# A gated cross-attention block: two ScalarE copies of unit 7 change places

### What is the reference?

```python
qh = split(layernorm(x) @ Wq.T + bq)        # 16 x 112 x 256, 16 heads of 16
kh = vh = split(ctx @ Wq.T + bq)            # 16 x 375 x 256
scores = where(mask == 0, -1e9, qh @ kh.T / sqrt(16))
a = softmax(scores) @ vh                    # heads joined again: 16 x 112 x 256
x = x + tanh(g_xattn) * (a @ Wo.T + bo)
y = layernorm(x)
q_y, q_rhs = round(y / y_scale), round(rhs / rhs_scale)      # int8, scales from the largest absolute value
x = x + tanh(g_ffn) * ((q_y @ q_rhs) * y_scale * rhs_scale)
```

### What was edited?

In unit 7, for the periods that have both, ScalarE's instruction order becomes exponential, `k_high`, `attn_copy`; it was exponential, `attn_copy`, `k_high`. Nothing else differs.

```diff
                     if u == 6 and has(t + 2):
                         v_copy(t + 2, 2)
+                    if u == 7 and has(t + 3):
+                        k_high(t + 3, 0)
                     if u == 7 and has(t - 1) and t < NB:
                         attn_copy(t - 1)
-                    if u == 7 and has(t + 3):
-                        k_high(t + 3, 0)
                     if u == 8 and has(t + 1):
                         max_copy(t + 1, 0)
```

### Where does the old version spend its time?

The page is one execution under the profiler, slowest core; times in us unless marked ns, Lnnn a source line. Parts: engine busy times, 40 slices in busy tenths (PEclk is TensorE's granted clock), DMA queues, the critical chain, the costliest instruction groups (busy, mean ns, idle before and its releaser), DMA issues.

```text
span 294.5 us, 9688 instructions
## 1 busy us (share of the span) xinstructions
PE 269.0 (91%) x3269; PEld 192.4 (65%) x3269; DVE 231.8 (79%) x797; ACT 188.9 (64%) x458; POOL 174.5 (59%) x425
## 2 busy tenths in 40 slices
PE   8596889999999999999999999999999999998831
PEld 7353566767777677767776766777777767766620
DVE  5749576877979897989888897979897979986453
ACT  9633468656666676767676766666675757657510
POOL 2566544745757676758586775667676757544230
PEclk9779999999999999999999999999999999999995
DMA  7667957952545455463645444545455433500101
GB/s 225 169 182 202 226 137 221 232 142 58 134 125 152 129 148 149 111 184 106 185 113 162 126 118 127 154 113 153 130 145 149 114 101 109 138 1 3 34 1 33
DMA packets 37537, 38.59 MB, mean 131 GB/s; under 512 B 17280, under 2 KB 35056, under 8 KB 37488
## 3 DMA queue, kind: packets, MB, share of 16 engines
q1 hardware_dynamic: 37488, 37.97, 47.5%
HBM read 11.57 MB, written 1.84 MB: 46 GB/s over the span
## 4 chain that ended last, share of the span: by engine, by line
PE 59%; issue 8%; DVE 8%; DMA 6%; SPq 6%; POOL 5%; ACT 5%; POOLq 0%; ACTq 0%; DVEq 0%
PE job_ps L359 19%; PE o_ps L359 11%; PE st_ps L359 11%; PE rows_ps L359 10%; SPq L284 4%; DVE masked_scores L733 3%; PE job_ps L372 3%; DMA q_stack<-m_t 3%; DMA bo_row<-bo_in 2%; ACT p_t L566 2%; PE job_ps L400 2%; ACT k_part L581 1%; DMA x_sb<-x_in 1%; PE job_ps L421 1%; SPq L272 1%
## 5 line engine op out<-in xcount | busy, mean ns | idle before, releaser
L733 DVE CUSTOM_DVE_ANT_0 masked_scores<-rows_ps,penalty 112x375 bf16<-112x375 f32 x256 | 131.4, 544 | 30.2 <-PE rows_ps L359 29.6
L566 ACT ACTIVATE p_t<-st_ps 128x448 f32<-128x448 f32 (+1 forms) x192 | 103.5, 542 | 38.9 <-PE st_ps L359 38.4
L359 PE MATMUL rows_ps<-k_stack,q_stack 96*112 96x375 bf16 x256 | 76.3, 338 | 1.9 <-DVE row_max L733 1.5
L359 PEld LDWEIGHTS st_ps<-q_stack,k_stack 99*128 99x128 bf16 x768 | 55.6, 99 | 27.8 <-ACT p_t L566 6.7
L359 PE MATMUL st_ps<-q_stack,k_stack 99*128 99x112 bf16 x768 | 69.4, 212 | 3.3 <-DMA q_stack<-m_t 1.4
L359 PE MATMUL o_ps<-p_t,v_ones 128*17 128x112 f32 (+1 forms) x1536 | 50.2, 261 | 0.1
L359 PE MATMUL job_ps<-ctx_sb,wq_sb 128*128 128x375 f32 x128 | 48.7, 504 | 0.4 <-DVE scale_row L899 0.4
L359 PEld LDWEIGHTS rows_ps<-k_stack,q_stack 96*112 96x112 bf16 x256 | 29.0, 128 | 20.4 <-issue 9.1
L359 PEld LDWEIGHTS o_ps<-p_t,v_ones 128*17 128x17 f32 (+1 forms) x1536 | 33.4, 97 | 11.7 <-issue 6.6
L977 POOL TENSOR_TENSOR k_part<-k_rest,k_part 128x375 bf16<-128x375 f32 x32 | 28.5, 892 | 19.9 <-DVE k_part L742 16.0
L574 ACT ACTIVATE k<-job_ps,bq_sb 128x375 f32<-128x375 f32 x32 | 18.3, 573 | 28.5 <-PE job_ps L359 28.5
(11 more groups left out here) (101 smaller groups left out, 396.3 us busy)
## 6 DMA issues: line engine op xcount, KB each, us to landing
k_stack<-k_part SPq DMA_DIRECT2D x96, 192.0 KB, 2.9
ctx_sb<-ctx_t_in SPq DMA_DIRECT2D x16, 375.0 KB, 3.6
q_stack<-q_part SPq DMA_DIRECT2D x96, 56.0 KB, 2.4
mask_sb<-mask_in SPq DMA_DIRECT2D x4, 656.2 KB, 6.9
x_sb<-x_in SPq DMA_DIRECT2D x8, 224.0 KB, 3.7
out_dram<-final SPq DMA_DIRECT2D x7, 224.0 KB, 3.0
q_stack<-m_t SPq DMA_DIRECT2D x32, 5.2 KB
wq_sb<-wq_t_in SPq DMA_DIRECT2D x1, 256.0 KB, 2.7
```

The lines of the kernel that those rows point to most:

```text
L359: return nc.tensor.matmul(out_, lhs_t, rhs, start=start, stop=stop, skip_group_check=True)
L566: nc.scalar.activation(p_t[0:CHUNK[c], n % NP_, :], st_ps[n % NT][0:CHUNK[c], 0:G * S], ACT.Exp).then_inc(s_p, 1)
L733: nc.vector.tensor_tensor_reduce(out=masked_scores[:, r % NR, :], in0=rows_ps[r % NR][0:S, 0:KEYS], in1=penalty[:, b, 0:KEYS], scale=1.0, ...
```

### How long did it take before?

| Engine | busy us | share of the span | instructions |
|---|---|---|---|
| TensorE, matmuls | 269.0 | 91% | 3269 |
| TensorE, weight loads | 192.4 | 65% | 3269 |
| VectorE | 231.8 | 79% | 797 |
| ScalarE | 188.9 | 64% | 458 |
| GpSimd | 174.5 | 59% | 425 |

### What was predicted before the run?

The prediction took TensorE to bound the steady periods; 12 waits shortened by 0.26 us each, 3.1 us in all, nearly all reaching the end, gave 295.0 us, with a range of 293.7 to 297.2.

### Faster or slower?

Run time went down by 0.7%.

The changed kernel takes 295.77 us (median of 10 runs, 294.8 to 297.05) against 297.86 us for the kernel before (10 runs, 295.57 to 299.74). The ratio is 0.993 with a 95% interval of 0.9901 to 0.9959, so the kernel became faster by 1.2 to 2.9 us. The profiled execution took 294.8 us, with a span of 293.0 us.

What follows compares the result with a forecast made beforehand.

Steps and rivals of the forecast that it cites:

- The cast fits into the 0.74 us in which ScalarE waits for the transpose.: ScalarE, after the exponential of unit 7: the key's 0.51 us cast fits the idle time; attention copy still starts at 158.61.
- 0.26 us per period, by the distance of the same pair (row scores, then a score tile) in unit 7.: TensorE's score tile of unit 9: starts at 159.60 instead of 159.86, limited by row scores plus unit 7's 0.36 us distance.
- 12 such waits, 3.1 us.: TensorE's weight loads wait for ScalarE's exponential 12 times, 5.3 us in all; 0.26 us saved each time gives 3.1 us.
- Nearly all of it reaches the end.: Whole kernel: nearly all of the 3.1 us shortens the total, since VectorE waits for TensorE and the output projection's rows come no later.
- the transfer of the maxima: Some periods: VectorE's maxima or their transfer may hold TensorE and lose a little of the gain; no size given.
- The way to a slower kernel: Transpose ready as the cast begins: attention copy up to 0.51 us late in 12 periods, 6.1 us, 304.1 us; slower chance 0.05.
- VectorE as the new bound: Steady periods: VectorE takes over the bound from TensorE and the time stays near 298 us; no separate chance given.

### Why was the prediction right, and by what it was too high?

The main cause of the gain is that ScalarE's cast of the key no longer stands between the attention copy and the exponential of unit 8, for which TensorE waited. The tile that needs this exponential started 0.62 us after the row scores before it, and starts 0.36 us after them with the change. An undisturbed period fell from 15.64 to 15.37 us, and the kernel from 297.86 to 295.77 us (ratio 0.993, 0.9901 to 0.9959). The forecast was 295.0 us, with 293.7 to 297.2 as its range: a gain of 3.0 us, of which 2.1 us were measured.

- *The cast fits into the 0.74 us in which ScalarE waits for the transpose.* Right: the copy still waits 0.35 us for the transpose, and is not late. The two halves of the mechanism were shown by runs. With the cast put even later, behind the exponential of unit 8 and the copy of the maxima, the kernel took 295.37 us, so what counts is that the cast is out of the way and not that the key is earlier. With the cast doubled in the kernel before, it took 302.28 us against 297.44 us, 0.40 us per period in most periods, so ScalarE's time at this place is paid in full. In the kernel before the key was ready at 156.42 us, when its copy ended, and yet its cast, placed behind the attention copy that waited for the transpose, did not start before 158.85 us. The Trainium skill, "TensorE: Matmul & The Clock Gate", Architectural detail, says that ScalarE's queue is strictly first in, first out. The trace agrees with that.

- *0.26 us per period, by the distance of the same pair (row scores, then a score tile) in unit 7.* Right: the new distance is 0.36 us, as there. The period itself gained 0.27 us.

- *12 such waits, 3.1 us.* The count was one too high. Eleven waits were of this kind, in periods 2 to 12; the twelfth in the table of waits (0.35 us at 256.98 us) belongs to a period that casts no key, and it is still there. In period 1, which casts a key as well, TensorE waits for VectorE's minimum of the mask, and the change brought nothing (16.24 us before, 16.25 us after). That makes 11 x 0.27 = 3.0 us.

- *Nearly all of it reaches the end.* This is the term that was mis-sized. Between the copies of period 2 and period 13 only 2.29 us arrived in the profiled execution, three quarters of it. I named the transfer of the maxima as a small loss; it was the main one. A 5.2 KB store of the maxima, which TensorE needs in unit 11, is issued behind loads of 375 and 224 KB. The loads do not come earlier when TensorE does between units 8 and 11, so where the store lands late, TensorE meets it sooner and waits longer. Period 10, without a loss of its own in the kernel before (15.65 us), took 15.83 us: the loads were issued 0.51 and 1.20 us after the attention copy (0.52 and 1.21 us before), the tile would have come 0.27 us sooner, and the store landed 5.34 us after the copy instead of 4.94 us. Why it took 3.67 us from its issue there, and 2.94 us in the kernel before, is not shown. With the store ahead of the loads from period 1 on, 9 periods from 2 to 10 took 15.64 us in the old order of ScalarE and, but for one, 15.36 or 15.37 us in the new; the change was worth 2.65 us from period 2 to 12. The rest up to 3.0 us is in periods 3, 11 and 12. There the traces show TensorE waiting for the other store of the maxima (heads 8 to 15), which had kept its place: 0.50, 0.46 and 0.66 us in the new order of ScalarE, and none, 0.42 and 0.54 us in the old one. No run moved that store. The timed runs do not separate 2.1 from 2.7 us; this point rests on traces. In period 10 of the changed kernel the store landed 3.67 us after its issue behind the loads, and 1.93 us after it ahead of them. The Trainium skill, "DMA: Bandwidth & Descriptors", Queues, rings and completion order, says that each DMA engine takes the descriptors of a ring in order, and that a transfer's semaphore increment lands only after all earlier writes of that engine. The traces agree with that.

- *The way to a slower kernel* was an attention copy held up by the cast, by up to 0.51 us in 12 periods. It did not occur, for the transpose is ready 0.35 us after the cast is done. *VectorE as the new bound* did not occur either: its wait for row scores stays (21.0 us between 60 and 260 us with the change, 20.2 us before).

### What carries over to other kernels?

Where an engine waits for one input and has other work whose inputs are ready, put that work ahead of the waiting instruction, up to the length of the wait (putting it behind the instruction that others wait for did as well here, 295.37 us), and read from the engine behind it how much of it was on its path: here a pair of instructions that runs elsewhere without the wait gave the gain per period to 0.01 us. Count the places by their own rows and not by the total of a table of waits, and ask for each period what TensorE waits for next: a fixed wait further on, here a small store queued behind large loads, takes back a part of the gain. An order that helps the steady periods can cost more in the first ones, so try it with the start left as it was.

### What had not been expected of the hardware

A 5.2 KB store issued behind 375 and 224 KB of loads on the same queue landed up to 3.67 us after its issue, and 1.93 us after it in the same period when it was issued ahead of them. Issuing it ahead of them in all periods removed TensorE's wait and cost more at the start: the loads then stood behind the wait for the maxima, the mask loads came right behind these loads, VectorE waited 5.0 us for a mask, and the kernel became slower (299.87 us) although its periods from 2 to 10 were the best of all.

The first attention copy came between 63.80 and 67.24 us in the six profiled executions of kernels whose first periods keep the old order of loads, while undisturbed periods of one kernel agree to 0.02 us; so much of the scatter of single runs probably lies ahead of that copy. Effects of a few tenths of a us are better read from the periods than from the total.
